# A recommendation tower behind attention over field pairs: tower blocks reordered, first shares over four banks

**Profiler page.** One profiled execution on the slowest core, in us unless ns is written; L12 is line 12 of the kernel. 1 busy time (PEld: TensorE's weight loads), 2 busy tenths in 40 slices (PEclk: granted clock), 3 DMA queues, 4 the chain that ended last, 5 costly groups with the idle time before them and its releaser, 6 DMA issues.

```text
span 2242.8 us, 94282 instructions
## 1 busy us (share of the span) xinstructions
PE 2222.9 (99%) x41952; PEld 1327.4 (59%) x41952; DVE 2136.8 (95%) x1987; ACT 1725.8 (77%) x2379; POOL 1070.2 (48%) x536
## 2 busy tenths in 40 slices
PE   8999999999999999999999999999999999999998
PEld 4555565565555655555566665655555565655654
DVE  7899999999999999999999999999999999999983
ACT  6777877877877777877877877777877877877772
POOL 8844444545436436445545446546444555446000
PEclk9999999999999999999999999999999999999999
DMA  5112121121211212121121212212122121211103
GB/s 176 56 41 64 55 68 45 52 71 46 75 40 58 72 42 69 56 58 56 51 60 58 73 36 61 73 35 76 53 58 60 51 59 58 70 41 54 50 30 95
DMA packets 125739, 134.67 MB, mean 60 GB/s; under 512 B 79744, under 2 KB 80400, under 8 KB 124688
## 3 DMA queue, kind: packets, MB, share of 16 engines
q1 hardware_dynamic: 108432, 93.96, 14.2%
q0 software_dynamic: 16896, 34.64, 6.1%
HBM read 83.44 MB, written 45.10 MB: 57 GB/s over the span
## 4 chain that ended last, share of the span: by engine, by line
PE 99%; ACT 0%; DVE 0%; DMA 0%; issue 0%; SPq 0%; DVEq 0%
PE raw L761 81%; PE scores L777 10%; PE raw L732 3%; PE raw L714 2%; PE raw L844 1%; PE raw L815 1%; PE raw L840 0%; ACT products L511 0%; DMA high<-in_gnn_t 0%; PE scores L732 0%; ACT high L432 0%; DVE products L690 0%; DVE mixed L642 0%; PE raw L719 0%; DVE high L595 0%
## 5 line engine op out<-in xcount | busy, mean ns | idle before, releaser
L761 PE MATMUL raw<-products,attn_wt 128*32 128x264 f32 x32768 | 1846.8, 386 | 0.5 <-ACT high L432 0.3
L761 PEld LDWEIGHTS raw<-products,attn_wt 128*32 128x32 f32 x32768 | 1078.3, 110 | 744.8 <-issue 3.9
L381 POOL DMA_INDIRECT x_turn<-in_tables,ids_sb x512 | 1046.2, 2043 | 779.4 <-PE raw L714 634.7
L576 DVE TENSOR_TENSOR products<-xt 128x2112 f32<-128x2112 f32 x512 | 1203.1, 2350 | 5.4 <-issue 5.4
L432 ACT ACTIVATE low<-raw,small_sb 128x528 f32<-128x528 f32 x1024 | 717.8, 701 | 290.7 <-PE raw L761 259.9
L432 ACT ACTIVATE high<-raw,g_shift,g_size 128x528 f32<-128x528 f32 x1024 | 810.9, 792 | 143.9 <-PE raw L761 47.0
L595 DVE SCALAR_TENSOR_TENSOR high<-low,g_low,high 128x528 f32<-128x528 f32 x1024 | 741.0, 761 | 32.0 <-ACT high L432 30.6
L777 PE MATMUL scores<-high,sign_col 128*32 128x264 f32 x3840 | 238.8, 388 | 1.8 <-DVE high L595 1.8
L777 PEld LDWEIGHTS scores<-high,sign_col 128*32 128x32 f32 x3840 | 119.5, 110 | 82.3 <-issue 2.3
L381 POOL DMA_INDIRECT x_last<-in_tables,ids_sb x16 | 18.4, 1149 | 220.9 <-PE raw L714 220.3
L646 DVE TENSOR_REDUCE ao<-mixed 128x1024 f32 (+1 forms) x64 | 78.2, 1222 | 8.6 <-DVE mixed L642 1.0
(11 more groups left out here) (52 smaller groups left out, 239.3 us busy)
## 6 DMA issues: line engine op xcount, KB each, us to landing
x_scratch<-x_turn SPq DMA_DIRECT2D x128, 256.0 KB, 3.6
x_mix<-x_scratch SPq DMA_DIRECT2D x128, 256.0 KB
x_turn<-in_tables,ids_sb POOLq DMA_INDIRECT x512
weights_scratch<-folded SPq DMA_DIRECT2D x16, 512.0 KB, 2.6
w_rows<-weights_scratch SPq DMA_DIRECT2D x64, 128.0 KB, 3.6
layer_scratch<-xt SPq DMA_DIRECT2D x1, 3072.0 KB, 13.7
high<-layer_scratch SPq DMA_DIRECT2D x2, 1024.0 KB, 6.2
high<-in_gnn_t SPq DMA_DIRECT2D x4, 256.0 KB, 5.3
```

The source lines that it names most:

```text
L381: return pool.indirect_dma_start(out, None, table, bass.IndirectOffsetOnAxis(ap=ids_sb[:, at:at + 1], axis=0))
L576: dve.tensor_tensor(products[parity][:].rearrange("p (q s i) -> p q s i", q=Q, i=F), left, right, ALU.mult).then_inc(products_ready, 1)
L761: last = pe.matmul(raw[UNITS * q:UNITS * (q + 1), at_ring + c, 0:HALF], attn_wt[:, UNITS * w:UNITS * (w + 1)], products[j][:, at:at + HALF ...
```

**Old kernel.**

| what | value |
|---|---|
| median of three runs | 2243.74 us |
| the profiled execution, and its span | 2244.56 us, 2242.8 us |
| TensorE (PE) busy | 2222.9 us, 99% of the span |
| VectorE (DVE) busy | 2136.8 us, 95% |
| ScalarE (ACT) busy | 1725.8 us, 77% |
| chain that ended last, on PE | 99% |
| first share of layer 1 starts | 6.03 us |
| last matmul of the last `hide` ends | 2178.68 us |
| a mix pair on PE | 1.16 us |
| w_rows (last tile's weights) load, issue to landing | 3.6 us each |
| layer-1 share of one block (1024 KB) back, issue to landing | 6.2 us |

**Reference program.**

```
e = stack(tbl_f[ids[:, f]] for f in 33 fields)            # 2048 x 33 x 128
inner = e[:, row] * e[:, col]                             # 528 pairs of fields
fm = relu(inner @ attn_W.T + attn_b)                      # 2048 x 528 x 128
attn = softmax(sum(gnn * fm, -1))                         # over the pairs
attn_output = sum(attn * inner, 1) * 100
h = concat([gnn, attn_output, gnn], 1)                    # 2048 x 384
y = relu(relu(h @ W_top1 + b1) @ W_top2 + b2) @ W_top3    # 512, 256, 1
```

**Modification.**

- In the tower, layer 1 of the next block stands ahead of layer 2 of a block; of the last block it stands between the two units of layer 2 of block 2. h1 and h2 have two homes each. The score of the last chunk and its softmax come after the first two units.
- The tower's banks follow the last chunk's ring of banks. The pairs of late mixes stand after other units.
- Layer 2 and layer 3 wait for each of their inputs on its own rather than for the last one.
- The shares of layer 1 use four banks (two of raw, two of scores) in turn, and ten matmuls of the 128 x 128 identity stand ahead of them.
- Chunk 3 is turned in chunk 1 and not together with chunk 2 in chunk 0.
- On the DMA queue, the shares of blocks 2 and 3 are loaded ahead of the last tile's weights, once the last score is made; y goes out in one transfer rather than four.

```diff
--- before.py
+++ after.py
@@ -82,6 +82,7 @@
 MIX_PAIRS = MIX_BEHIND // 2
 IDS = ALL_CHUNKS * R
 SHARES_FIRST = 10
+IDLE_ROUNDS = 10
 
 assert 2 * HALF == PAIRS and HALF <= BANK and WAVES * UNITS == P
 assert R * FM == P and Q * P == BANK
@@ -90,26 +91,39 @@
 def tower_order():
 
 
-    order = []
+    order = [(1, 0, c) for c in range(L1)]
     for blk in range(BLOCKS):
-        order += [(1, blk, c) for c in range(L1)]
+        if blk + 1 < BLOCKS - 1:
+            order += [(1, blk + 1, c) for c in range(L1)]
         if blk > 0:
             order.append((3, blk - 1, 0))
-        order += [(2, blk, c) for c in range(L2)]
+        order.append((2, blk, 0))
+        if blk == BLOCKS - 2:
+            order += [(1, blk + 1, c) for c in range(L1)]
+        order += [(2, blk, c) for c in range(1, L2)]
     return order + [(3, BLOCKS - 1, 0)]
 
 
 TOWER = tower_order()
 
 
-MIXES_AFTER = {(2, 0, 0): 1, (2, 1, 0): 1, (2, 1, 1): 1, (3, 1, 0): 1, (2, 2, 0): 1}
+MIXES_AFTER = {(1, 1, 3): 1, (2, 0, 1): 1, (1, 2, 3): 1, (2, 1, 0): 1, (2, 1, 1): 1}
 assert sum(MIXES_AFTER.values()) == MIX_PAIRS
+
+
+SCORES_BEFORE = 2
 
 
 def late_mixes(n):
 
     first = ALL_CHUNKS // 2 - MIX_PAIRS + sum(MIXES_AFTER.get(bank, 0) for bank in TOWER[:n])
     return range(2 * first, 2 * (first + MIXES_AFTER.get(TOWER[n], 0)), 2)
+
+
+def tower_bank(n):
+
+    w = 1 + n % 4 // 2
+    return 2 * wave_slot(ALL_CHUNKS - 1, R - 1, w) + n % 2
 
 
 def guest_slot(n, i):
@@ -216,8 +230,9 @@
         w1_gnn = high_flat[:, 2 * B:2 * B + H1]
         w1_ends = high_flat[:, 2 * B + H1:2 * B + 3 * H1].rearrange("p (c n) -> p c n", n=H1)
         y_rows = low_flat[:, 0:B // Q]
-        h1 = products[1][:, 0:L1 * BLOCK].rearrange("p (c n) -> p c n", n=BLOCK)
-        h2 = products[0][:, 0:L2 * BLOCK].rearrange("p (c n) -> p c n", n=BLOCK)
+        h1 = [products[1 + i][:, 0:L1 * BLOCK].rearrange("p (c n) -> p c n", n=BLOCK) for i in range(2)]
+        h2 = [products[0][:, L2 * BLOCK * i:L2 * BLOCK * (i + 1)].rearrange("p (c n) -> p c n", n=BLOCK)
+              for i in range(2)]
 
         staged = xt[:, 1].rearrange("p b f -> p (b f)")
         l1_gnn = [l1_first[:], x_turn[:].rearrange("p k r d -> p (k r d)"),
@@ -285,9 +300,13 @@
 
             return banks[:, bank, :].rearrange("p (a x) -> p a x", a=PER_ROWS)[:, :, FM * (R * k + r):FM * (R * k + r + 1)]
 
+        def share_bank(n):
+
+            return raw[:, 4 + n % 2, 0:BLOCK] if n % 4 < 2 else scores[:, n % 2, 0:BLOCK]
+
         def late_home(u):
 
-            return (scores, 0) if u // 2 % 2 else (raw, 4)
+            return (scores, 0) if u // 2 % 2 else (raw, 2 * wave_slot(ALL_CHUNKS - 1, R - 1, WAVES - 1))
 
         skew_write = skewed[:, 0:F * (FX + 1)].rearrange("p (i w) -> p w i", w=FX + 1)
         skew_read = skewed[:, 0:F * FX].rearrange("p (i w) -> p i w", w=FX)
@@ -362,17 +381,16 @@
             for k in range(TURNS_HELD):
                 sp.wait_ge(x_stored[k], 16 * ALL_CHUNKS // TURNS_HELD)
             load_l1(1)
-            turn_weights(TILES - 1, 1)
+            sp.wait_ge(scored, 2 + ALL_CHUNKS)
             for blk in range(2, BLOCKS):
                 load_l1(blk)
+            turn_weights(TILES - 1, 1)
             for u in range(ALL_CHUNKS - CHUNKS, ALL_CHUNKS):
                 load_mix(u)
             sp.wait_ge(tower_taken, len(TOWER))
-            for q in range(Q):
-                sp.dma_start(y.rearrange("(k q b) one -> q k (b one)", q=Q, b=P)[q:q + 1],
-                             y_rows[UNITS * q:UNITS * q + 1].rearrange("one (k b) -> one k b", b=P)
-                             ).then_inc(y_stored, 16)
-            sp.wait_ge(y_stored, 16 * Q)
+            sp.dma_start(y.rearrange("(k q b) one -> q k (b one)", q=Q, b=P),
+                         y_rows[0:P:UNITS].rearrange("q (k b) -> q k b", b=P)).then_inc(y_stored, 16)
+            sp.wait_ge(y_stored, 16)
 
         @block.gpsimd
         def _(pool):
@@ -482,7 +500,9 @@
                                 act.wait_ge(l1_stored, 16)
                             if last_half(v) is not None:
                                 keep_last(v, guest_slot(n, 2))
-                            keep_turned(v, 2, guest_slot(n, 1))
+                            keep_turned(v, 1 if n == 0 else 2, guest_slot(n, 1))
+                    elif j == GUESTS_AT and n == 1:
+                        keep_turned(n + TURN_AHEAD, 1, wave_slot(n, j, 0))
                     if n % CHUNKS == 1 and n > 1 and j < 2:
                         exp(n // CHUNKS - 1, j)
                     relu(R * n + j, n, n % 2, j)
@@ -495,23 +515,24 @@
                     keep_turned(0, 1, 0)
                 act.wait_ge(l1_product, n + 1)
                 home, at = (l1_first, n) if n < L1 else (staged, n - L1)
-                act.activation(home[:, BLOCK * at:BLOCK * (at + 1)], raw[:, 4 + n % 2, 0:BLOCK], ACT.Identity,
+                act.activation(home[:, BLOCK * at:BLOCK * (at + 1)], share_bank(n), ACT.Identity,
                                bias=b1_sb[:, n % L1:n % L1 + 1]).then_inc(l1_kept, 1)
             keep_turned(1, 1, 1)
             act.wait_ge(g_step, G_STEPS)
             for n in range(ALL_CHUNKS):
                 chunk(n)
-            for h in range(2):
-                exp(TILES - 1, h)
-
             for n, (layer, blk, c) in enumerate(TOWER):
-                bank = raw[:, n % 4, :]
+                if n == SCORES_BEFORE:
+                    for h in range(2):
+                        exp(TILES - 1, h)
+                bank = raw[:, tower_bank(n), :]
                 if layer == 1:
                     act.wait_ge(l1_summed, L1 * blk + c + 1)
-                    act.activation(h1[:, c, :], h1[:, c, :], ACT.Relu).then_inc(tower_taken, 1)
+                    act.activation(h1[blk % 2][:, c, :], h1[blk % 2][:, c, :], ACT.Relu).then_inc(tower_taken, 1)
                 elif layer == 2:
                     act.wait_ge(tower_ready, n + 1)
-                    act.activation(h2[:, c, :], bank, ACT.Relu, bias=b2_sb[:, c:c + 1]).then_inc(tower_taken, 1)
+                    act.activation(h2[blk % 2][:, c, :], bank, ACT.Relu, bias=b2_sb[:, c:c + 1]
+                                   ).then_inc(tower_taken, 1)
                 else:
                     act.wait_ge(tower_ready, n + 1)
                     act.activation(y_rows[:, blk * P:(blk + 1) * P], bank[:, 0:P], ACT.Copy
@@ -679,15 +700,16 @@
             all_tiles(nc, dve, tile)
             for s in range(STEPS * TILES - SUM_BEHIND, STEPS * TILES):
                 add_halves(s, 1, s % R)
-            find_max(TILES - 1)
             for n, (layer, blk, c) in enumerate(TOWER):
+                if n == SCORES_BEFORE:
+                    find_max(TILES - 1)
                 if layer == 1:
                     if c == 0 and blk == 0:
                         dve.wait_ge(l1_kept, L1)
                     elif c == 0:
                         dve.wait_ge(l1_loaded[blk], 16)
                     dve.wait_ge(tower_ready, n + 1)
-                    dve.tensor_tensor(h1[:, c, :], raw[:, n % 4, :], l1_gnn[blk][:, BLOCK * c:BLOCK * (c + 1)],
+                    dve.tensor_tensor(h1[blk % 2][:, c, :], raw[:, tower_bank(n), :], l1_gnn[blk][:, BLOCK * c:BLOCK * (c + 1)],
                                       ALU.add).then_inc(l1_summed, 1)
                 if n == L1 - 1:
                     fold(TILES - 1)
@@ -748,9 +770,11 @@
                         positive(pe, mix_copied, u + 2)
                     elif guests and w == 2:
                         if v < ALL_CHUNKS:
-                            pe.wait_ge(kept, v + 2)
+                            pe.wait_ge(kept, v + 1 if n == 0 else v + 2)
                     else:
                         pe.wait_ge(hidden_ready, WAVES * s + w + 1)
+                    if n == 1 and j == GUESTS_AT and w == 0:
+                        pe.wait_ge(kept, n + TURN_AHEAD + 1)
                     if s == 0 and w == 1:
                         pe.wait_ge(kept, TURN_AHEAD)
                     elif s == 0 and w == 2:
@@ -791,7 +815,8 @@
                     if last_half(v) is not None:
                         evicted(R * n + GUESTS_AT - 1, WAVES - 1)
                     turn(v, 0, guest_slot(n, 1), guest_slot(n, 2))
-                    turn(v + 1, 1, guest_slot(n, 1))
+                    if n > 0:
+                        turn(v + 1, 1, guest_slot(n, 1))
 
             def chunk(n):
 
@@ -799,6 +824,9 @@
                 hide(n, 1)
                 if n % 2 == 0:
                     guests(n)
+                elif n == 1:
+                    evicted(R * n + GUESTS_AT - 1, WAVES - RING)
+                    turn(n + TURN_AHEAD, 0, wave_slot(n, GUESTS_AT, 0))
                 if n % CHUNKS == 1:
                     positive(pe, exp_ready, 2 * (n // CHUNKS))
                 if n > 0:
@@ -811,11 +839,13 @@
                 blk, c = n // L1, n % L1
                 if c == 0:
                     pe.wait_ge(gt_in[blk], 16)
```

(21 more changed lines are left out.)

**Outcome.** Run time stayed within half a per cent, down by 0.29%.

The changed kernel took 2236.37 us as the median of nine runs (2235.41 to 2240.47), the kernel before 2243.71 us beside it (2242.79 to 2244.96): a ratio of 0.9971 with a 95% interval of [0.9961, 0.9981], 7.3 us less. Three of the nine executions took 2239.6 to 2240.5 us and six 2235.4 to 2236.6; the experiments come back to that. The profiled execution took 2235.47 us and its span was 2233.6 us, 9.2 us under the span before.

The account below looks back on a forecast made before the run. The prediction took TensorE to bound the kernel, with waits on it for 99% of the span. Start 3.5 + tower 5.4 - new stall 3 + store 1.9 = 7.8 us less, giving 2236.0 us, range 2232.0 to 2239.5.

Parts of the forecast that it names:

- Start: First layer-1 shares on TensorE: identity matmuls fill its idle time and four banks remove a wait, 3.5 us less.
- The ceiling of 3.9 us: Start of the kernel: 18.1 us for sixteen shares against 14.2 us at back-to-back pace, the most that could be gained.
- Tower: Behind the last chunk: 5.4 us of TensorE waits removed, about 3 us of new stall added, 2.4 us less.
- The removal: Tower: nearly all of TensorE's 3.6 us layer-2 waits for relus and 1.8 us wait for the last score go, 5.4 us.
- The new wait: Tower, second late pair of mixes: moved forward, its data come after the last tile's weights, a stall of about 3 us.
- one block's lead for layer 1: Tower: with two layer-1 matmuls ahead of the score, it covers nearly all waits, layer 2's for relus being 3.6 us.
- Store: End of the kernel: y goes out in one issue of about 0.7 us, not four taking 2.65 us; 1.9 us less.
- turning chunk 3 later: Early chunks: keeps chunk 3's gathers off the path while everything later on TensorE moves with the start; no time of its own.

**Why the prediction was right on the time, and where its steps were off.**

The cause of the outcome: TensorE sets the end of this kernel, and the change took idle and half-paced time from it in three places outside the long middle. By the two profiled spans the start gave 2.82 us, the tower 4.47 and the store of y 1.91, together 9.2; by the medians the kernel went from 2243.71 to 2236.37 us. The forecast of 2236.0 us, from 3.5 + 2.4 + 1.9 = 7.8 us less, came out close in part by luck: the start gave 0.7 us less than forecast and the tower 2.1 us more, and the medians, with three longer executions among the nine after, differ by 1.9 us less than the two spans.

Most of the tower's share is waits of TensorE that are gone: 3.6 us in layer 2 for relus and 1.8 us for the last score, against 1.15 us of a new wait. What removes the 3.6 us is shown: with the old order of units and waits for the last input put back together, layer 2 waits 3.7 us again, and with only one of the two put back it does not wait.

**Start, 3.5 us forecast, 2.8 measured.** The ceiling of 3.9 us was taken as if the identity matmuls would remove nearly all of the slow first shares. The first `hide` came 3.19 us sooner (24.83 to 21.64). With only the identity matmuls left out it still came 2.38 us sooner, at 22.45, so they are worth 0.81 us: they leave one slow share where their absence leaves two. The larger part comes with the four banks and what else changed there (no run has the four banks alone): shares that follow each other at 0.86 us against about 0.95 before (four evictions in 3.81 us), over 13 shares 1.2 us, and two slow shares against three. Why the third was slow before was not tried. Then 0.4 us is lost again on the way to the last `hide`, and the turn of chunk 3 by itself, which the forecast put at nothing, is where it shows: the hides behind the second turn still start 3.18 us sooner (33.58 to 30.40), but the first score, which now has chunk 3's turn of 0.46 us ahead of it, only 2.64 us (47.81 to 45.17). The turn it was taken out of got shorter (0.71 to 0.46 us), and the wait behind that one longer (0.30 to 0.55 us).

In all these starts the first shares take about 1.7 us, behind idle time or behind the identity matmuls, and the later ones 0.86 with four banks (about 0.95 with two), while the profile's granted clock reads 1.00 there. The Trainium skill, "TensorE: Matmul & The Clock Gate", section on the HAM clock gate, says that the throttled state is the default and that activity releases it. The pace agrees; the granted clock of this stretch does not show it.

**Tower, 2.4 us forecast, 4.5 measured.** The forecast removed 5.4 us of waits (3.6 of layer 2 for relus, 1.8 for the last score) and put 3 us back for the mixes that had moved forward, whose data come behind the last tile's weights. The removal was right. The new wait was in the right place, the second late pair, but measured 1.15 us (1.4 and 1.6 in two more traces of the same tower). TensorE was ready there 17.4 us after the last `hide`, as forecast; the fold left 1.5 us earlier, as forecast too. What was mis-sized is the rest of that chain, from the issue of the weights' store to that of the first load of `x_mix`, which ended the wait: 6.4 us (2184.32 to 2190.73) against 7.6 before (2188.68 to 2196.32), where the forecast allowed some 0.7 us more than before. The first load of the weights did come later behind the store (4.1 us against 2.6, with 2 MB of shares ahead on the queue), but the four loads were issued in 2.2 us instead of 3.7, and the issues of the shares, 1.3 us with the gaps beside them, no longer stand between the weights and `x_mix`. The forecast had counted these 1.3 us in.

The reason given for the removal was only half of it. The forecast held that one block's lead for layer 1 takes the waits for relus away. With the old order and a wait for each input they are gone as well, with the new order and waits for the last input too; only with neither do they return (that trace also has the zeroings later; h1 and h2 have two homes in all four):

| tower, first to last matmul, us | wait for each input | wait for the last input |
|---|---|---|
| order of the change | 55.18 (55.63, 56.14) | 56.13 |
| order of before | 53.78 | 58.52 |

The numbers in brackets are the same tower in two more traces. A wait for each input does it in the old order because a unit of layer 2 has four inputs: three matmuls of 0.9 us run before the last relu is wanted, and that relu comes only about 1.5 us after the last matmul of layer 1. The new order adds nothing to that and brings the mixes forward to where their data are not there yet: it is 1.4 to 2.4 us slower than the old one with a wait for each input, 1.15 us or more of it that wait. Likewise the two units ahead of the last score are not worth the 1.8 us of the wait they cover. With the score ahead of them again that wait is back and the late pair's is gone, as the pair depends on the same score; the tower took 55.71 us, within the spread of the changed one. The old order with a wait for each input and the zeroings later, to which these numbers point as the shortest, was not run.

**Store, 1.9 us forecast, 1.91 measured.** One issue of 0.70 us in place of four in 2.65 us; this is read from the two traces, as no run has it alone.

**Not foreseen.** The forecast said that turning chunk 3 later keeps its gathers off the path, and took every later thing to move with the start. The gathers of chunk 5 did not move with it: the last left GpSimd at 59.1 us, before at 55.8, while TensorE wants its rows 2.6 us sooner. Three of nine executions of the changed kernel took 2239.6 us or more. Their own traces were not taken, but variants with the same start show, in executions 3.8 to 5.5 us longer than their shortest, a wait of 2.3 to 2.7 us for chunk 5's rows and after it scoring at half pace. With the zeroings on GpSimd moved behind these gathers the longest of seven took 2238.5 us, but three still took 2237 us or more; those are not explained. Without the identity matmuls, whose start is 0.8 us later and whose last gather of chunk 5 leaves at 56.3 us, none of seven showed a lowered mean clock, which fits the late gathers but does not rule out another part for the identity matmuls.

**What to carry to other kernels.**

Waiting for each input of an accumulation separately can hide a whole eviction chain without any new order; try it before reordering. (Here the second homes of h1 and h2 were kept in every run, so whether it does so without them is not shown.) Before covering a wait, look at what is waited for next: if both hang on the same event, the gain is only the difference. When the start of a pipeline is pulled forward, check the producers that did not move, with their slack in numbers.

**What was not expected of the hardware.**

The gathers did not merely fail to come sooner: they came later. Before VectorE's first pairwise product (`products<-xt`) a gather holds GpSimd 0.94 to 1.3 us, beside the products many take 2 to 3.4 us (others 0.9 to 1.4). From the timeline of the kernel after:

```profile
16.26 0.95 POOL L399 DMA_INDIRECT x_turn<-in_tables,ids_sb  x1 [0.30 <-issue]
...
17.22 2.36 DVE L597 TENSOR_TENSOR products<-xt 128x2112 f32<-128x2112 f32 x1 [2.51 <-issue]
17.51 2.88 POOL L399 DMA_INDIRECT x_turn<-in_tables,ids_sb  x1 [0.30 <-issue]
```

The first product comes 2.75 us sooner than before (19.97), so more gathers fall into the slow time, and GpSimd's zeroing behind the gathers of chunk 3 starts at 31.93 us instead of 29.03. From the last issue of chunk 5's gathers to TensorE's need of them it was 9.5 us before (55.8 to 65.3), 3.6 after (59.1 to 62.7), and with the score first nothing (62.4 to 62.5). The Trainium skill, "SBUF — State Buffer", section "Who interferes with whom", says that a VectorE instruction with two SBUF inputs contends with a GpSimd instruction that reads SBUF. The times agree; that this port is the cause was not tried by itself. The same section reports of a probe that `tensor_tensor` did not stall a DMA there; for these gathers the longer times above decide.

The clock also fell in the disturbed executions: with the score first, TensorE was busy 0.53 of 2.80 us, then the granted clock was 0.50, the lower level of 1.2 GHz, and 0.57 over the next 2.5 us of full work, before it was back at 1.00.
